# Two layer norms' inverse deviations computed on GpSimd (add, power) instead of on ScalarE (Ln, Exp), in an eight-core attention and feed-forward layer

**Profiler page.** One profiled execution on the slowest core, in us unless ns is written; L12 is line 12 of the kernel. 1 busy time (PEld: TensorE's weight loads), 2 busy tenths in 40 slices (PEclk: granted clock), 3 DMA queues, 4 the chain that ended last, 5 costly groups with the idle time before them and its releaser, 6 DMA issues.

```text
span 1895.0 us, 45386 instructions; the slowest of 8 cores (1882.6 to 1895.0 us)
## 1 busy us (share of the span) xinstructions
PE 1666.4 (88%) x15511; PEld 844.1 (45%) x15778; DVE 788.4 (42%) x1640; ACT 1293.0 (68%) x1738; POOL 491.6 (26%) x665
## 2 busy tenths in 40 slices
PE   3789899898899999999899999999988989988955
PEld 1334444454444445444444445444444444544522
DVE  3423345443464434344364534344254534531324
ACT  0145787788736687778846688778855678778951
POOL 0222322131142413122142413113124322213101
PEclk9989999999999999999999999999999999999976
DMA  7774454362274745244153726334245634422123
GB/s 150 137 141 112 89 127 114 77 123 49 68 168 129 126 117 110 50 129 88 42 161 81 182 62 168 55 115 96 40 119 125 159 88 126 93 66 67 22 64 111
DMA packets 332333, 196.53 MB, mean 104 GB/s; under 512 B 289039, under 2 KB 305423, under 8 KB 332112
## 3 DMA queue, kind: packets, MB, share of 16 engines
q1 hardware_dynamic: 326656, 184.64, 40.9%
q0 software_dynamic: 4656, 8.92, 3.2%
q10 hardware_dynamic: 800, 0.05, 0.0%
HBM read 85.00 MB, written 33.55 MB: 63 GB/s over the span
## 4 chain that ended last, share of the span: by engine, by line
PE 63%; DVE 9%; issue 8%; ACT 7%; DMA 5%; SPq 5%; POOL 2%; DVEq 0%; ACTq 0%; POOLq 0%
PE psS L527 19%; PE psF L527 18%; PE psS L559 13%; PE psO L583 11%; ACT s_probs L763 4%; DVE s_xln L710 3%; SPq L507 2%; ACT s_ct L777 2%; DVE s_st L696 2%; DMA s_xlnT<-s_xln 2%; DVE s_xr L724 1%; POOL s_probs L838 1%; DMA s_xr<-x 1%; DMA s_xl<-x 1%; DVE s_combn L685 1%
## 5 line engine op out<-in xcount | busy, mean ns | idle before, releaser
L763 ACT ACTIVATE s_probs<-psS 128x1024 bf16<-128x1024 f32 (+2 forms) x1280 | 1065.5, 899 | 449.7 <-PE psS L559 444.2
L838 POOL TENSOR_TENSOR s_probs<-s_probs,s_tril 128x256 bf16<-128x256 bf16 x512 | 335.3, 675 | 1297.7 <-ACT s_probs L763 1297.7
L583 PEld LDWEIGHTS psO<-s_v,s_probs 128*128 128x128 bf16 x8704 | 350.7, 98 | 210.3 <-issue 85.5
L583 PE MATMUL psO<-s_v,s_probs 128*128 128x65 bf16 x8704 | 378.2, 194 | 39.9 <-DVE s_combn L685 28.4
L559 PE MATMUL psS<-s_q,s_k 64*128 64x512 bf16 (+3 forms) x1280 | 363.4, 353 | 16.3 <-ACT s_probs L763 8.5
L559 PE MATMUL psS<-s_qx,s_k 64*128 64x512 bf16 (+3 forms) x1280 | 363.6, 353 | 15.5 <-ACT s_probs L763 14.9
L527 PE MATMUL psF<-s_xlnT,s_wqk 128*128 128x512 bf16 x910 | 243.4, 390 | 37.3 <-DMA s_xlnT<-s_xln 24.7
L527 PE MATMUL psS<-s_xlnT,s_wqk 128*128 128x512 bf16 x1010 | 257.7, 383 | 9.6 <-issue 4.6
L680 DVE RECIPROCAL s_rc<-psO 128x4 f32<-128x4 f32 x256 | 45.2, 177 | 324.3 <-PE psO L583 323.3
L527 PEld LDWEIGHTS psS<-s_xlnT,s_wqk 128*128 128x128 bf16 x1064 | 95.1, 98 | 142.2 <-issue 47.0
L527 PEld LDWEIGHTS psF<-s_xlnT,s_wqk 128*128 128x128 bf16 x984 | 86.5, 99 | 161.4 <-issue 84.6
(11 more groups left out here) (67 smaller groups left out, 1005.6 us busy)
## 6 DMA issues: line engine op xcount, KB each, us to landing
s_xr<-x SPq DMA_DIRECT2D x66, 512.0 KB, 5.8
out<-s_xr SPq DMA_DIRECT2D x64, 512.0 KB, 3.3
s_xl<-x SPq DMA_DIRECT2D x62, 512.0 KB, 5.0
s_qx<-s_q SPq DMA_DIRECT2D x256, 64.0 KB, 2.0
s_k<-s_kst SPq DMA_DIRECT2D x512, 32.0 KB, 2.0
s_wqk<-wqk_p POOLq DMA_DIRECT2D x8, 512.0 KB, 6.4
s_wv<-wv_r POOLq DMA_DIRECT2D x4, 512.0 KB, 6.8
s_ct<-s_combn SPq DMA_TRANSPOSE x128, 2.6
```

What stands on the lines that cost most here:

```text
L583: mm = e.matmul(psO[:, t * 65:(t + 1) * 65], P[:, o:o + 128], s_v[:, (kt * NH + h) * 65:(kt * NH + h + 1) * 65], start=first and j == 0 an ...
L763: e.activation(s_probs[(a % 2) * 2 + j][:, c0:c1], psS[:, o + c0:o + c1], AF.Exp, bias=0.0, scale=0.125).then_inc(expd, 1)
L838: e.tensor_tensor(dg, dg, tri, ALU.mult).then_inc(masked, 1)
```

**Starting point.**

- times of 3 runs: 1894.2, 1924.74, 2095.49 us (median 1924.74)
- the profiled execution: span of the slowest core: 1895.0 us (all cores 1882.6 to 1895.0)
- time nearest to that execution's span, among the three: 1894.2 us
- TensorE busy: 1666.4 us, 88%
- ScalarE busy: 1293.0 us, 68%
- VectorE busy: 788.4 us, 42%
- GpSimd busy: 491.6 us, 26%
- chain that ended last: PE 63%, VectorE 9%, issue 8%, ScalarE 7%, DMA 5%, GpSimd 2%
- mean granted TensorE clock of the core: 0.971

**Computes.**

```python
def _layernorm(x, axis=-1, eps=1e-5):
    m = jnp.mean(x, axis=axis, keepdims=True)
    v = jnp.var(x, axis=axis, keepdims=True)
    return (x - m) / jnp.sqrt(v + eps)

# attention, on n1 = layernorm(x); x is (32, 2048, 1024) float32, 16 heads of 64
qkv = n1 @ attn_w.T + attn_b
mask = jnp.arange(n)[:, None] <= jnp.arange(n)[None, :]
scores = jnp.einsum('bhki,bhqi->bhkq', k, q) / math.sqrt(HEAD)
probs = jax.nn.softmax(jnp.where(mask, scores, NEG_INF), axis=2)
combined = jnp.einsum('bhkq,bhkl->bhql', probs, v)
x = x + (combined.transpose(0, 2, 1, 3).reshape(b, n, HIDDEN) @ out_w.T + out_b)

# feed-forward, on n2 = layernorm(x)
s = jnp.einsum('btd,dm->btm', n2, Win) + bin_
h = jax.nn.relu(s[..., None] * W1 + b1)
g = jnp.einsum('btmh,mh->btm', h, W2) + b2
x = x + jnp.einsum('btm,md->btd', g, Wout) + bout
```

**Modification.** The step LR leaves ScalarE's list and enters GpSimd's. Instead of Ln (with epsilon as bias) and Exp (scale -0.5), GpSimd adds 1e-5 to the variances and raises the sums to the power -0.5, elementwise against a constant tile of -0.5. The first two LR steps stand right behind GpSimd's wait for the third tile of x and its first weight load. GpSimd's masks move from step S to the next step A or XB in the list, so that an LR between the two comes ahead of the mask. ScalarE's bias tile of epsilon is now only the input of its warm-up activation.

```diff
--- before.py
+++ after.py
@@ -339,6 +339,7 @@
         s_b2 = sb("s_b2", [64, 1], F32)
         s_eps = sb("s_eps", [128, 1], F32)
         s_warm = sb("s_warm", [128, 1], F32)
+        s_mhalf = sb("s_mhalf", [128, 2], F32)
         s_st = [sb(f"s_st{i}", [128, 48], F32) for i in range(2)]
         s_mv = [sb(f"s_mv{i}", [128, 8], F32) for i in range(2)]
         s_rs = [sb(f"s_rs{i}", [128, 4], F32) for i in range(2)]
@@ -403,7 +404,7 @@
         attended, recipd, normed = sem("attended"), sem("recipd"), sem("normed")
         stat = [sem(f"stat{k}") for k in range(2)]
         mean = [sem(f"mean{k}") for k in range(2)]
-        lnd = [sem(f"lnvar{k}") for k in range(2)]
+        vard = [sem(f"vareps{k}") for k in range(2)]
         rstd = [sem(f"rstd{k}") for k in range(2)]
         xlnd = [sem(f"xln{k}") for k in range(2)]
         relud, biased = sem("relud"), sem("biased")
@@ -661,7 +662,8 @@
 
         def vector(e):
             w = Waiter(e)
-            e.memset(s_eps[:, :], 1e-5)
+            e.memset(s_eps[:, :], 0.0)
+            e.memset(s_mhalf[:, :], -0.5)
             e.memset(s_g[64:65, :], 1.0)
             e.memset(ones[0:1, 0:128], 1.0)
             e.memset(s_v[:, :].rearrange("p (t l) -> p t l", l=65)[:, :, 64:65], 1.0).then_inc(init, 1)
@@ -762,14 +764,6 @@
                         o = slot[a, j] * 1024
                         e.activation(s_probs[(a % 2) * 2 + j][:, c0:c1], psS[:, o + c0:o + c1], AF.Exp, bias=0.0,
                                      scale=0.125).then_inc(expd, 1)
-                elif s.kind == "LR":
-                    w.wait_ge(init, 1)
-                    w.wait_ge(mean[a], 4 * i + 2 * b + 2)
-                    var = s_mv[a][:, b * 4:b * 4 + 4].rearrange("p (j k) -> p j k", k=2)[:, :, 1:2]
-                    rs = s_rs[a][:, 2 * b:2 * b + 2]
-                    e.activation(rs.unsqueeze(2), var, AF.Ln, bias=s_eps[:, 0:1]).then_inc(lnd[a], 1)
-                    w.wait_ge(lnd[a], 2 * i + b + 1)
-                    e.activation(rs, rs, AF.Exp, scale=-0.5).then_inc(rstd[a], 1)
                 elif s.kind == "RE":
                     out_of_psum(w, ("SC", i, b, 0))
                     w.wait_ge(consts, 16 * 6)
@@ -813,8 +807,35 @@
                                 fmat_h.rearrange("(c p) f -> p c f", c=8)).then_inc(ld_ffn, 16)
                     e.dma_start(s_wout[:, :], wout_h).then_inc(ld_ffn, 16)
 
+            def inverse_deviation(i, a, b):
+
+                w.wait_ge(mean[a], 4 * i + 2 * b + 2)
+                var = s_mv[a][:, b * 4:b * 4 + 4].rearrange("p (j k) -> p j k", k=2)[:, :, 1:2]
+                rs = s_rs[a][:, 2 * b:2 * b + 2]
+                if i:
+                    w.wait_ge(xlnd[a], 4 * i + 2 * b - 2)
+                e.tensor_scalar(rs.unsqueeze(2), var, 1e-5, None, ALU.add).then_inc(vard[a], 1)
+                w.wait_ge(vard[a], 2 * i + b + 1)
+                e.tensor_tensor(rs, rs, s_mhalf[:, 0:2], ALU.pow).then_inc(rstd[a], 1)
+
+            def mask_diagonals(r):
+
+                if not rounds[r][4]:
+                    return
+                for j in range(2):
+                    c0, step = (0, 512) if j == 0 else (256, 256)
+                    dg = s_probs[(r % 2) * 2 + j][:, c0:c0 + 2 * step].rearrange(
+                        "p (h c) -> p h c", h=2)[:, :, 0:128]
+                    tri = s_tril[:, :].unsqueeze(1).broadcast_to([128, 2, 128])
+                    w.wait_ge(expd, 2 * r + j + 1)
+                    e.tensor_tensor(dg, dg, tri, ALU.mult).then_inc(masked, 1)
+
+            scored_round = masked_round = -1
+            w.wait_ge(init, 1)
             w.wait_ge(ld_xr[2], 16)
             wqk(0)
+            for half in range(2):
+                inverse_deviation(0, 0, half)
             for k in range(2):
                 w.wait_ge(xt_in[k], 32)
             wv_part(0, 0)
@@ -827,17 +848,16 @@
             for s in steps:
                 i, a, b = s.i, s.a, s.b
                 if s.kind == "S":
-                    if not rounds[a][4]:
-                        continue
-                    for j in range(2):
-                        c0, step = (0, 512) if j == 0 else (256, 256)
-                        dg = s_probs[(a % 2) * 2 + j][:, c0:c0 + 2 * step].rearrange(
-                            "p (h c) -> p h c", h=2)[:, :, 0:128]
-                        tri = s_tril[:, :].unsqueeze(1).broadcast_to([128, 2, 128])
-                        w.wait_ge(expd, 2 * a + j + 1)
-                        e.tensor_tensor(dg, dg, tri, ALU.mult).then_inc(masked, 1)
+                    scored_round = a
                     if i == 0:
                         late_weights(rounds[a][1])
+                while s.kind in ("A", "XB") and scored_round > masked_round:
+                    masked_round += 1
+                    mask_diagonals(masked_round)
+                if s.kind == "A":
+                    continue
+                if s.kind == "LR" and (i or a):
+                    inverse_deviation(i, a, b)
                 elif s.kind == "XB":
                     for r in range(2):
                         out_of_psum(w, ("BR", 0, r, 0))
```

**Estimate beforehand.** The prediction took TensorE to bound the kernel and summed -9 + 1.6 + 0.5 + 4 = -3 us, giving 1891 us against the fastest run of 1894.2 us. The range was 1876 to 1920 us.

**After the run.** Slower: a run takes 0.75% more time than it did.

The changed kernel takes 1905.85 us (median of 5 runs, 1901.13 to 1911.55) against 1894.2 us before on the same chip. The ratio is 1.0075, 95% interval 1.005 to 1.01, which is 14 us of 1893: inside 2%, but clear of the noise and on the other side of the forecast of 1891 us. (Some runs, two of the three behind the median of 1924.74 us among them, are disturbed, with a lower granted clock on one die and a longer time, and the ratios leave them out.)

A forecast was written before the change was run, and what follows sets the result against it.

The forecast's parts named there:

- ScalarE's relief, -9 us: Work removed from ScalarE: a fifth to a quarter of TensorE's 40.3 us of waits for ScalarE comes back, about -9 us.
- The start, +1.6 us: Before the first matmul: the first deviation step, at 10.1 us, now comes behind a GpSimd weight load, +1.6 us.
- The end, +0.5 us: At the end of the kernel: about 0.5 us more.
- The price of the pair, 0.3 to 0.7 us: GpSimd's add and power per step: estimated 0.3 to 0.7 us for both, beside 0.5 us on ScalarE.
- VectorE's waits for the deviations stay about as they are: VectorE's waits for the deviations, 20.8 us in total, were to stay about the same with the pair on GpSimd.
- Late masks, +4 us: GpSimd's list: it now waits for the statistics in front of masks and bias additions, +4 us on late masks.
- The strongest way to the other side: Power takes some 3 us on GpSimd; each of 64 steps holds VectorE, TensorE loses 45 us in all, about 1940 us.

**Why the prediction was wrong.**

The prediction said 1891 us, 3 us less than the fastest run of the kernel before. Measured were 1905.85 against 1894.2 us, a ratio of 1.0075 (1.005 to 1.01), and 1.0083 (1.0067 to 1.01) in a second comparison. The time lay in the range, 1876 to 1920 us, and within 2%; the direction was wrong. That the range held owes something to luck, since the two main terms, 9 us back from ScalarE and 4 us for late masks, both measured nothing, and the losses that came stood elsewhere.

**The main cause** is what GpSimd now does to VectorE at a place where TensorE waits for VectorE. At the normalization of the second layer norm in stages 2, 6, 10 and 14 TensorE stood 1.86 us for VectorE instead of 0.81. Half of that 1.05 us, 0.52 us, is VectorE starting the normalizations later, because it waits for the deviations: the add and the power start behind a bias addition in GpSimd's list, and take 1.07 us together where ScalarE's pair took 0.59. The other 0.53 us is that a bias addition, pushed behind the pair, runs beside the four normalizations, which then take 2.53 us, not 1.98. Each half was taken away alone: with a product of 194 ns in place of the power of 707 ns the loss at the place fell from 1.0 to 0.5 us (kernel 1.0033, 1.002 to 1.0045); with that bias addition held until the normalizations were done it fell to 0.4 us (1.0043, 1.0015 to 1.0071). With both away, and a reordering of the last stage that made the end 1.3 us longer than in the changed kernel, it was gone, and the kernel took 1.0009 (0.9996 to 1.0022) of the time before. Both edits act in all stages, not in four places alone, and the same stall stands in some cores at the same point of stages 4, 8 and 12: with the eight cores averaged, TensorE stood 1.47 us there in stage 12 before, 1.98 and 2.46 us in two profiled runs of the changed kernel, and 0.80 us with both halves away.

**The clock more than doubled the bill in some cores.** Behind this longer stall of 1.85 to 1.87 us the granted clock fell from 2.4 to 1.2 GHz in 14 of 64 places (two profiled runs of the changed kernel, 8 cores, stages 2, 6, 10, 14). In the kernel before and five variants of the two, with a stall of 0.7 to 1.6 us at the same places, it fell in none of 192. In stages 4, 8 and 12 it fell in 8 of 48 places of the changed kernel's two profiled runs, in none of 24 of the kernel before, and in 9 of 120 of the five variants; all 17 stand behind stalls of 1.64 to 2.68 us. Where it fell in the first four stages, the next rounds came 1.4 to 1.6 us later. Since the metric is the slowest of eight cores, a cost that strikes a core now and then counts for more there than in the median core: in the first five runs the median core took 1898.5 us and the slowest 1904.3, against 1886.1 and 1891.6 us before. The Trainium skill, "TensorE: Matmul & The Clock Gate", section "HAM oscillation — how this bites in real kernels", counts the price of a throttled stretch as half of its length. The records here have the clock low for 3.4 us each time, for which that makes an estimate of 1.7 us; the traces have 1.4 to 1.6 us, a little less.

The terms of the sum, one by one:

- *ScalarE's relief, -9 us.* This step failed: it gave back a fifth to a quarter of the 40.3 us that TensorE waits for ScalarE. ScalarE's work fell from 1293.0 to 1266.8 us, but TensorE's waits for exponentials stayed (23.4 us before, 22.7 after), so did those for the feed-forward activations (16.9 and 17.7 us), and ScalarE's waits for scores grew from 444.2 to 495.9 us, by the 50.6 us that it had waited for statistics. With the deviations left out altogether, and nothing put on GpSimd, the kernel gained 3 us (0.9984, 0.9975 to 0.9994), 1.6 us of them at the end and none in the stages. The forecast took a share of a wait that was there for other reasons: with no deviations in ScalarE's list TensorE still waited 22.8 us for exponentials, in 45 pieces of at most 1.1 us, where it was 23.4 us in 47 pieces before.
- *The start, +1.6 us.* It did not come: the first matmul ran at 25.1 us before and 25.0 us after (medians of eight cores). The first deviation step came only 0.8 us later, at 11.6 instead of 10.8 us; the 10.1 us that the forecast started from are of one of the two earliest cores. And VectorE normalized the third and fourth tile at 19.4 us before and at 19.1 after: before, that had waited for a transpose by DMA anyhow.
- *The end, +0.5 us.* The cause was seen, the size was not: 2.0 us (56.7 to 58.7 us from the last head to the end). The eight bias additions of the last stage, 8.94 us in a row, stand ahead of the pair, so that VectorE waits 2.85 us for the deviations, not 0.93. With ScalarE's deviations put back and GpSimd's pair left in as idle work the end was as short as before (56.2 us), so this is the dependence and not GpSimd's load.
- *The price of the pair, 0.3 to 0.7 us.* It took 0.22 and 0.71 us, 1.07 us from start to end with the gap between. A mask of 32,768 elements in 0.65 us was no bound for a power: the same instruction as a product takes 0.19 us.
- *VectorE's waits for the deviations stay about as they are.* As a total even less: 14.7 us against 20.8. But the total hides where they lie: in the four places VectorE waited for nothing before, and 0.42 us each time after, with TensorE waiting behind it.
- *Late masks, +4 us.* They cost nothing: TensorE's wait for masks was 9.9 us before and 9.6 after. What GpSimd delayed to the harm of others was a bias addition, and through the engine beside it, not through its own result.
- *Not in the sum at all: normalizations slowed by GpSimd.* Of VectorE's 1636 instructions behind the initialization only these changed in length; those on the residual tile took 80.0 instead of 73.1 us in all (medians over the cores, added up). That total alone proves little, for with the deviations left out and nothing on GpSimd it was 77.8 us. What counts is the place: in each of the four one normalization took 1.16 us, where it had been 0.62 us. The statistics on the same tile stayed at 89.6 us. The Trainium skill, "SBUF — State Buffer", section "Who interferes with whom", says that VectorE and GpSimd share a pair of ports, that a tensor_scalar in one of VectorE's two-port modes needs it, and that the one that comes second is held until the other's instruction is over. The traces agree on who is struck. On the size they differ from it, and the measurement decides: with four bias additions and four normalizations side by side the latter took 5.02 us, less than the 6.5 us that 4.6 and 1.92 us would make one after the other.

The strongest way to the other side that the prediction named, a power of 3 us and 45 us lost, did not come either. The way that did come was smaller and lay in the order of GpSimd's list.

**What the located costs add up to.** The typical core (the median of the eight) lost 12.4 us in the first comparison and 11.6 us in the second. An estimate from the two profiled runs of the changed kernel, as means over the eight cores: TensorE's stall at the first two normalizations of the second layer norm, over stages 2, 4, 6, 8, 10, 12 and 14, was 7.3 us before and 12.2 and 12.9 us after, so 5.0 and 5.6 us more; 9 and 13 falls of the clock at 1.5 us each are 1.7 and 2.4 us a core; the end is 2.0 and 2.5 us longer. That is 8.7 us of 12.4, and 10.5 of 11.6. With GpSimd doing its pair for nobody, and VectorE reading ScalarE's deviations, the kernel took 1.0043 (1.0029 to 1.0057) of the time before, and the same sum gives 3.9 us of stalls, 0.9 us of falls and an end 0.6 us shorter: 4.2 us of the 5.7 that the typical core lost. With the product it gives 4.0 us of 4.1.

**What stays open.** With the bias addition held, the stalls together are no longer than before (7.3 us) and the end is 2.2 us longer, but the typical core lost 5.7 us; the held addition may cost elsewhere, which no run shows. The other 1 to 4 us of the changed kernel are not located either.

**What to carry to other kernels.**

Moving small work to an idle engine has three prices beside its duration: its place in that engine's list, what it pushes back there, and what the pushed work then runs beside. Read them at the one place where the bottleneck engine waits for the consumer, not from totals over the span: here the consumer's total wait fell by 6 us while the kernel lost 14. And time taken from an engine that waits for the bottleneck was worth nothing here in the stages; the test is to leave that work out altogether and see whether the bottleneck's waits for the engine shrink.

**What the runs showed of the hardware.**

- A power of 128x2 float32 elements on GpSimd took 707 ns, a product of the same tiles 194 ns, an addition of a constant 217 ns.
- A VectorE normalization (float32 to bfloat16, 128x512, 0.54 us alone) took 1.16 us beside a GpSimd addition of 128x512, where VectorE's statistics on the same tile did not change (89.6 us in all); four normalizations beside four such additions took 5.02 us, not 1.92. GpSimd paid too: 1.32 us for an addition that takes 1.15 alone.
- TensorE's granted clock fell from 2.4 to 1.2 GHz in 14 of the 64 places where it had stood idle for 1.86 us, and in none of the 192 where, at the same point of the same work, it had stood idle for 0.7 to 1.6 us. At that point in stages 4, 8 and 12 there were 17 more falls in 192 places, all behind 1.64 to 2.68 us. Each of the 14 falls cost 1.4 to 1.6 us.
